# A convolutional attention layer: projection of the attention's output in f16 halves, the order around the turned quotient, and the next image's input loaded during the MLP

## The chip, the core and the metric

The kernel runs on one core of one Trainium2 chip. The metric is the device time of one execution in microseconds (us): 4820.01 before the change, the median of 3 runs (4816.23 to 4825.82). The work is split over TensorE (PE in the rows; PEld is its weight load), VectorE (DVE), ScalarE (ACT), GpSimd (POOL) and the DMA queue that SyncE (SP) feeds. Each engine works through its own list of instructions in order and is tied to the others by semaphores alone.

## What is computed

One layer of a network over four images of 256 channels and 64 x 64 pixels, all in f32 at its borders. Cut to what matters:

```python
B, C, H, W = 4, 256, 64, 64; HID = 4 * C; 8 heads of 32 channels
gn(x)     = (x - m) / sqrt(var + 1e-5)            # 32 groups of 8 channels, over the image
n1        = ln(g)                                 # layer norm over the channels, g = gn(x)
for r in (1, 2, 3):                               # dilations
    q, k, v = conv1x1(n1, qkv_r)                  # 256 -> 3 * 256
    o   = softmax(q . unfold3(k, r) * 32**-0.5) . unfold3(v, r)   # 9 neighbours a pixel and head
    t_r = g + (o @ proj_r + proj_b_r)
xc1       = relu(bn(conv1x1(g, tc_conv) + b))
pool      = relu(bn(conv1x1(mean(g), tc_pool)))   # one value a channel, broadcast
tr        = relu(bn(conv1x1(cat[xc1, t1, t2, t3, pool], tc_trans) + b))
h         = bn(gelu(conv1x1(ln(tr), c1) + b))     # 256 -> 1024
h         = bn(gelu(depthwise3x3(h) + b + h))
out       = x + tr + bn(conv1x1(h, c2) + b)       # 1024 -> 256
```

The kernel folds each `proj_r` into the part of `tc_trans` that reads `t_r` (`comp_w`), so that the attention's output needs one matmul. Where f32 accuracy is wanted from f16 matmuls, both operands are split in a high and a low half (`high = f16(x)`, `low = f16(x - high)`), and three products are summed: high by high, high by low, low by high.

## The kernel before

Everything below is written out by hand: every engine has its own block of code, and the waits (`wait_ge` on a semaphore, raised by `then_inc`) are the only order between engines. All of it stands in a loop over the four images, with one copy of the code for all four. An image goes through five stages.

**Group norm and pooling** (`group_norm` on VectorE, `gn_and_pool` on TensorE). SyncE loads the image into `g` (two DMAs of 2 MB), VectorE takes the statistics (L1153), TensorE and ScalarE turn them into a scale, and VectorE normalises `g` in place by two instructions of 4096 columns (L1173). Then come two groups of eight small f32 matmuls with VectorE's steps between and behind them (L774, L780), the pooled branch. TensorE does both groups ahead of the front stage.

**Front** (`front`). Eight chunks of 512 pixels: high half of `g` by ScalarE (L1407), low half by GpSimd (`input_low`, L686), centring matmuls (L799), variance, the convolution branch, and the layer norm's output as halves in `n1`. `g` then takes the running sum of the branches.

**Attention** (`attention` on each engine). The image is cut, for each dilation, in 8, 8 and 9 strips; a strip has 8 or 9 blocks of 8 x 8 queries and 10 x 10 keys: 209 blocks an image, in one order. Turn `n` of every engine's list deals with several blocks at different steps. On TensorE: scores of block n (L859), turning of the maxima of n-1 (L865), transposed scores of n-2 (L873, L876), turning of the quotient of n-6 (`turn_out`, L892), weighing of the values of n-5 (`weigh`, 12 matmuls, L886), and then at most one task (`make`): six matmuls for queries (q) or keys (k), L917, or twelve of half the width for values (v), L908. On ScalarE: the task's high half (L1485, L1491, L1496), copy of the maxima of n-1 (L1460), copy of the turned quotient of n-6 (`copy_out`, L1473), two exponentials of n-2 (L1453, L1454). On VectorE: maxima of n (L1231), the task's low half (L1253 to L1261), the reciprocal and the quotient of n-5 (`normalise`, L1236, L1241). On GpSimd: the low half of the weights (L670) and the gathering of keys (L658, L661).

When a strip's blocks are done, its output (`attn`, two buffers of one strip) is projected onto `g`: tasks of the kind "p", two a strip, at the strip's seventh and eighth block of the strip behind (`PROJECT_AT`). They stand on TensorE between the turning of the maxima and the transposed scores (L902, two f32 matmuls of 512 columns, which the trace shows as four), and VectorE adds the result (`add`, L1270). In 15 of the 25 strips the tasks of the eight blocks are q q k v k v P P (P is a projection step).

Buffers tie the turns together: the high weights `ph` have three buffers, so the exponentials of block n-2 wait until block n-5 is weighed; the turned quotient lies in the same bank as the output of the weighing two blocks later, so weighing n-5 waits until the quotient of n-7 is read. The tasks' results lie in two banks in turn.

**Layer norm 2** and the **MLP** (`layer_norm2`, `walk_mlp`): nine strips, the last of one row of pixels. The MLP's first matmuls (L998) read `n1`; those of the eighth strip are its last readers. SyncE loads the residual's rows and stores the output for each strip (`residual`).

## Time and profile before

| | |
|---|---|
| time, median of 3 runs | 4820.01 us |
| profiled execution | 4825.77 us |
| its span | 4823.9 us |
| TensorE busy | 4039.0 us, 84% |
| VectorE busy | 3663.3 us, 76% |
| ScalarE busy | 3079.5 us, 64% |
| GpSimd busy | 2915.8 us, 60% |
| blocks of attention, all images (exponentials' count) | 836 |
| attention of the second image, about | 1415 to 2020 us |
| change from the second to the third image | 2452.3 to 2494.8 us |

Busy shares are means over stages with different limits. In the rows the first number is the start in us from the span's start, the second how long the instructions lasted; what stands in brackets is the idle time of that engine ahead of it and what ended it. In a span where one engine waits for another, the later start tells more than the share. A matmul's length holds its way through the array, so a series of them is read by the distance of its starts.

### The profile page before, as it was taken

The page shows a single profiled execution, that of the slowest core. Times are in us where ns is not written, and L with a number is a line of the kernel's source. Part 1 is how long each engine was busy: PE and PEld are TensorE (multiplying, and loading weights), DVE is VectorE, ACT ScalarE, POOL GpSimd, SP SyncE. Part 2 cuts the span into 40 slices and gives each one's busy share as a digit, 9 for nine tenths or more (in the row PEclk, how much of TensorE's full clock was granted, in tenths as well). Part 3 has the DMA queues.
Part 4 walks back from the last instruction along what each step waited for, and adds up shares of the span by engine and source line. Part 5 has one row for each costly group of instructions (what it writes and reads, how often), then busy time and mean ns, then how long its engine had stood idle before and what let it go on. Part 6 is the DMA issues. An engine that isn't in the chain of part 4 may idle for free.

```text
span 4823.9 us, 113210 instructions
## 1 busy us (share of the span) xinstructions
PE 4039.0 (84%) x35576; PEld 2437.8 (51%) x35576; DVE 3663.3 (76%) x7343; ACT 3079.5 (64%) x5980; POOL 2915.8 (60%) x3717
## 2 busy tenths in 40 slices
PE   2889997799489999779948999978985799986897
PEld 1357765344236766534423667643332477764343
DVE  4767776699677777579966777758996677775898
ACT  0478887455248888745525888864553588885554
POOL 0357778466336777746623777865662377784665
PEclk6999999899699999989979999989997999998998
DMA  4044443000114444300011444420001244441000
GB/s 164 4 96 99 98 105 79 31 22 26 59 21 97 100 98 100 88 13 26 26 50 33 99 102 98 98 75 13 26 27 50 51 98 101 98 99 57 22 26 23
DMA packets 474252, 313.15 MB, mean 65 GB/s; under 512 B 264932, under 2 KB 453344, under 8 KB 470240
## 3 DMA queue, kind: packets, MB, share of 16 engines
q1 hardware_dynamic: 473696, 306.31, 24.9%
q8 instruction: 279, 4.57, 0.4%
q14 instruction: 277, 2.27, 0.2%
HBM read 148.18 MB, written 74.60 MB: 46 GB/s over the span
## 4 chain that ended last, share of the span: by engine, by line
PE 50%; ACT 18%; DVE 12%; issue 11%; POOL 4%; SPq 2%; DMA 2%; ACTq 0%; DVEq 0%; POOLq 0%
PE bank L1014 8%; PE bank L902 7%; PE bank L1027 6%; PE bank L998 6%; DVE bank L1350 4%; PE bank L917 4%; ACT work L1454 3%; ACT work L1453 3%; PE bank L886 3%; ACT room L1460 2%; ACT keys L1491 2%; ACT work L1496 2%; ACT work L1473 2%; PE bank L814 2%; PE bank L908 2%
## 5 line engine op out<-in xcount | busy, mean ns | idle before, releaser
L670 POOL TENSOR_TENSOR work<-work 100x512 f16<-100x512 f32 x836 | 966.4, 1156 | 550.5 <-ACT work L1454 509.3
L1350 DVE SCALAR_TENSOR_TENSOR bank<-keys,dw_w,bank 128x512 f32<-128x512 f32 (+2 forms) x1696 | 1175.2, 704 | 98.3 <-PE bank L1014 45.8
L917 PE MATMUL bank<-n,qkv_w 128*128 128x512 f16 x2352 | 582.0, 384 | 81.9 <-DVE keys L1253 41.3
L1231 DVE TENSOR_REDUCE mx<-bank 128x4 bf16<-128x400 f32 x836 | 480.7, 575 | 153.8 <-PE bank L859 135.7
L1014 PE MATMUL bank<-keys,room 128*128 128x512 f16 (+1 forms) x2304 | 544.5, 382 | 12.7 <-POOL keys L609 12.3
L1027 PE MATMUL bank<-room,keys 128*128 128x512 f16 (+2 forms) x1728 | 409.0, 377 | 157.8 <-POOL room L616 151.3
L1241 DVE TENSOR_TENSOR work<-bank,rec 64x128 f32<-64x128 f32 x1672 | 482.7, 289 | 40.5
L1460 ACT ACTIVATE room<-bank 4x512 f16<-4x512 bf16 x836 | 493.4, 590 | 22.3 <-PE bank L865 1.9
L1453 ACT ACTIVATE work<-bank 100x512 f16<-100x512 f32 x836 | 495.3, 593 | 15.0 <-PE bank L886 4.1
L658 POOL COPY work<-keys 128x400 f16<-128x400 f16 x836 | 443.9, 531 | 96.2 <-DVE keys L1253 96.2
L1454 ACT ACTIVATE work<-bank 100x512 f32<-100x512 f32 x836 | 498.3, 596 | 0.0
L1577 ACT ACTIVATE room<-bank,hvec 128x512 f16<-128x512 f32 (+2 forms) x288 | 184.3, 640 | 482.8 <-DVE bank L1350 474.2
L616 POOL TENSOR_TENSOR room<-room 128x512 f16<-128x512 f32 (+2 forms) x288 | 302.8, 1052 | 260.6 <-ACT room L1578 260.3
L886 PE MATMUL bank<-work 100*128 100x65 f16 x10032 | 447.0, 193 | 0.0
L661 POOL COPY work<-keys 64x400 f16<-64x400 f16 x836 | 443.7, 531 | 0.0
L886 PEld LDWEIGHTS bank<-work 100*128 100x128 f16 x10032 | 422.4, 98 | 9.9
L998 PE MATMUL bank<-n,work 128*128 (+1 forms) x1536 | 407.9, 406 | 20.8 <-DVE n L1307 20.8
L902 PE MATMUL bank<-work,comp_w 128*128 128x512 f32 x800 | 397.9, 622 | 2.1 <-ACT work L1473 1.8
L1473 ACT ACTIVATE work<-bank 128x128 f32<-128x128 f32 (+2 forms) x836 | 248.6, 297 | 229.9 <-PE bank L892 214.7
L1253 DVE TENSOR_TENSOR keys<-bank,keys 64x512 f16<-64x512 f32 x384 | 265.8, 692 | 151.7 <-ACT keys L1491 148.9
L1014 PEld LDWEIGHTS bank<-keys,room 128*128 128x128 f16 x2304 | 227.0, 99 | 293.1 <-POOL keys L609 18.0
L859 PE MATMUL bank<-work,room 96*128 96x100 f16 x3344 | 289.2, 208 | 88.3 <-ACT room L1460 53.2
(161 smaller groups left out, 7653.8 us busy)
## 6 DMA issues: line engine op xcount, KB each, us to landing
work<-vimg SPq DMA_DIRECT2D x836, 101.6 KB
vimg<-work SPq DMA_DIRECT2D x384, 130.0 KB, 2.6
room<-work SPq DMA_DIRECT2D x512, 64.0 KB, 2.0
room<-work SPq DMA_DIRECT2D x288, 72.0 KB, 2.1
g<-x_dram SPq DMA_DIRECT2D x8, 2048.0 KB, 10.1
room<-work SPq DMA_DIRECT2D x512, 32.0 KB, 2.0
room<-x_dram SPq DMA_DIRECT2D x56, 256.0 KB, 3.1
out_dram<-room SPq DMA_DIRECT2D x56, 256.0 KB, 2.2
```

Source lines behind the costliest of these rows:

```text
L670: nc.gpsimd.tensor_tensor(ph[n % 3][:, 1], pb[n % 3], ph[n % 3][:, 0], ALU.subtract).then_inc(weights_low, 1)
L886: last = mm(pv_out[n % 2][:, j * 65:(j + 1) * 65], ph[n % 3][:, s0, j * P:(j + 1) * P], vb[n % NV][:, s1, j, :], start=(m == 0), stop=(m = ...
L902: last = mm(to[:, :], comp_w[:, task.r - 1, hp, task.part * P:(task.part + 1) * P], attn[task.at % 2][:, hp].rearrange("p r w -> p (r w)") ...
L917: last = mm(to[:, :], qkv_w[:, s0, task.r - 1, k, col:col + P], n1[:, s1, k, y:y + (QB - 1) * r + 1:r, :], start=(m == 0), stop=(m == 5))
L998: last = mm(bank[3 + m % 2][:, :], c1_w[:, s0, k, j * P:(j + 1) * P], n1[:, s1, k, bass.ds(s * CH_ROWS + m // HT * CH_ROWS, CH_ROWS), :], ...
L1014: last = mm(tap_bank[j][:, k0 * W:k1 * W], diag[:, j, k, s0, :], hb16[j % 2][:, s1, k0:k1, k:k + W], start=(i + k == 0), stop=(i == 2 and ...
L1027: last = mm(bank[5 + t][:, k0 * W:k1 * W], c2_w[:, s0, j, t * P:(t + 1) * P], h2h[m % 2][:, s1, k0 * W:k1 * W], start=(j == 0 and i == 0), ...
L1241: last = v.tensor_tensor(an[q, n % 2], o_[q, :, HD * hp:HD * hp + HD], rec[q, n % 2, :].unsqueeze(2).to_broadcast([NQ, PAIRS, HD]), ALU.mult)
L1350: last = v.scalar_tensor_tensor(sums, win, dw_w[:, m, k:k + 1], sums, ALU.mult, ALU.add)
L1453: fn(ph[n % 3][:, 0], bank[4 + n % 2][0:NK, :], ACT.Exp, scale=HD ** -0.5)
L1454: fn(pb[n % 3], bank[4 + n % 2][0:NK, :], ACT.Exp, scale=HD ** -0.5).then_inc(exp_done, 1)
L1460: fn(qe[blk.strip.index % 2][MAXROW:MAXROW + PAIRS, :, blk.turn, :], bank[n % 2][MAXROW:MAXROW + PAIRS, 448:448 + P // 2].bitcast(BF16).un ...
```

## The change

Four things, in the words of the code:

1. `attn` and `comp_w` become f16 halves. ScalarE's `copy_out` writes the high half of the turned quotient, and a new instruction of VectorE, `low_out`, subtracts it from the bank and writes the low half; it waits for `at_copied` and raises `at_low`. It stands behind the low halves and the `add`, and ahead of `normalise`. A projection step becomes six f16 matmuls. `weigh` and the projection step now wait for `at_low`, where they waited for `at_copied`. Setup has three more subtractions of 512 columns.
2. On TensorE `turn_out` stands behind `weigh`.
3. On ScalarE `copy_out` stands behind the two exponentials.
4. The next image's input is loaded into the place of `n1` (`xs`), once the MLP's last reading of `n1` is done (`ahead`, in the eighth strip's `residual`); the first image's is loaded as before. The last image's SyncE code stands apart from the loop, as it loads nothing. The statistics read `xs`; the normalisation goes from `xs` to `g` in 16 instructions of 512 columns, and ScalarE starts on each chunk. The pooled means are ready ahead of that. TensorE's second group of pool matmuls (`pool_out`) comes behind the second chunk of the front, VectorE's last three steps of it (`branch_bias`) behind the front.

```diff
         def low_out(b, blk):                              # new, VectorE
+            dve.wait_ge(at_copied, nth(b, blk.index + 1))
+            v.tensor_tensor(in_strip(blk, 1), turned_out(blk), in_strip(blk, 0), ALU.subtract).then_inc(at_low, 1)
...
         def attention(b):                                 # VectorE
-                for n in range(NB + 5):
+                for n in range(NB + 6):
...
                     if n in PROJECT_BY_BLOCK:
                         add(b, FIND["p", 0, *PROJECT_BY_BLOCK[n]])
+                    if 0 <= n - 6 < NB:
+                        low_out(b, BLOCKS[n - 6])
                     if 0 <= n - 5 < NB:
                         normalise(b, n - 5)
...
         def weigh(b, n):                                  # TensorE
-                pe.wait_ge(at_copied, nth(b, max(n - 1, 0)))
+                pe.wait_ge(at_low, nth(b, max(n - 1, 0)))
...
                 if task.kind == "p":
-                    pe.wait_ge(at_copied, nth(b, STRIPS[task.at].blocks[-1].index + 1))
-                    for hp in range(2):
-                        last = mm(to[:, :], comp_w[:, task.r - 1, hp, task.part * P:(task.part + 1) * P],
-                                  attn[task.at % 2][:, hp].rearrange("p r w -> p (r w)"), start=(hp == 0), stop=(hp == 1))
+                    pe.wait_ge(at_low, nth(b, STRIPS[task.at].blocks[-1].index + 1))
+                    for m, (s0, s1, hp) in enumerate(terms):
+                        last = mm(to[:, :], comp_w[:, s0, task.r - 1, hp, task.part * P:(task.part + 1) * P],
+                                  attn[task.at % 2][:, s1, hp].rearrange("p r w -> p (r w)"), start=(m == 0), stop=(m == 5))
...
+                    if 0 <= n - 5 < NB:
+                        weigh(b, n - 5)
                     if 0 <= n - 6 < NB:
                         turn_out(b, n - 6)
-                    if 0 <= n - 5 < NB:
-                        weigh(b, n - 5)
...
         def attention(b):                                 # ScalarE
+                    if 0 <= n - 2 < NB:
+                        exps(b, n - 2)
                     if 0 <= n - 6 < NB:
                         copy_out(b, BLOCKS[n - 6])
-                    if 0 <= n - 2 < NB:
-                        exps(b, n - 2)
...
+            def input_in(b):                              # SyncE
+                for t in range(CT):
+                    sp.dma_start(xs[:, t, :], xv[b, :, t, :]).then_inc(x_in, 16)
-            def residual(b, s, k0, k1):
+            def residual(b, s, k0, k1, ahead=False):
...
+                if ahead:
+                    sp.wait_ge(c1_ready, (b + 1) * NCH * HT + START)
+                    input_in(b + 1)
...
         def group_norm(b):                                # VectorE
-                        last = v.bn_stats(st[:, t, c, :], g[:, t, c * CHUNK:(c + 1) * CHUNK])
+                        last = v.bn_stats(st[:, t, c, :], xs[:, t, c * CHUNK:(c + 1) * CHUNK])
...
-                v.tensor_tensor(pin, mv[:, :, 0], gm, ALU.subtract)
-                for t in range(CT):
-                    last = v.tensor_scalar(g[:, t, :], g[:, t, :], gr[:, t:t + 1], gnb[:, t:t + 1], ALU.mult, ALU.subtract)
-                step(last)
-                v.tensor_tensor(pg, pin, gr, ALU.mult).then_inc(g_ready, 1)
+                step(v.tensor_tensor(pin, mv[:, :, 0], gm, ALU.subtract))
+                v.tensor_tensor(pg, pin, gr, ALU.mult).then_inc(pg_ready, 1)
+                for c in range(NCH):
+                    for t in range(CT):
+                        cols = slice(c * CHUNK, (c + 1) * CHUNK)
+                        last = v.tensor_scalar(g[:, t, cols], xs[:, t, cols], gr[:, t:t + 1], gnb[:, t:t + 1], ALU.mult, ALU.subtract)
+                    last.then_inc(g_ready, 1)
```

The change moves instructions on three engines inside a block. On TensorE, from a strip's first projection step to the second one, before (L873 and L876 are the transposed scores, L892 the turning, L886 the weighing):

```order
L902 MATMUL bank<-work,comp_w 128x512 x2
L873 MATMUL bank<-room,work 100x128 x4
L876 MATMUL bank<-room,work 100x128 x4
L892 MATMUL bank<-matc,work 128x128
L886 MATMUL bank<-work 128x65 x12
L856 REGISTER_ALU
L859 MATMUL bank<-work,room 128x100 x4
```

And in the same place now (L925 is the projection step, L909 the weighing, L915 the turning):

```order
L925 MATMUL bank<-work,comp_w 128x512 x6
L896 MATMUL bank<-room,work 100x128 x4
L899 MATMUL bank<-room,work 100x128 x4
L909 MATMUL bank<-work 128x65 x12
L915 MATMUL bank<-matc,work 128x128
L879 REGISTER_ALU
L882 MATMUL bank<-work,room 128x100 x4
```

The projection step has six matmuls for two, and the turning went behind the weighing. On ScalarE, one key block, before (L1491 keys' high half, L1460 copy of the maxima, L1473 copy of the turned quotient, L1453 and L1454 the exponentials):

```order
L1491 ACTIVATE keys<-bank 64x8x64 x2
L1459 REGISTER_ALU
L1460 ACTIVATE room<-bank 4x4x128
L1473 ACTIVATE work<-bank 128x16x8
L1453 ACTIVATE work<-bank 100x512
L1454 ACTIVATE work<-bank 100x512
```

And now (L1533, L1504, L1497, L1498, L1516 in that order of roles, the copy of the turned quotient last):

```order
L1533 ACTIVATE keys<-bank 64x8x64 x2
L1503 REGISTER_ALU
L1504 ACTIVATE room<-bank 4x4x128
L1497 ACTIVATE work<-bank 100x512
L1498 ACTIVATE work<-bank 100x512
L1516 ACTIVATE work<-bank 128x16x8
```

The same instructions, with the copy behind both exponentials.

## Rows read from the trace of the kernel before

**Rows 1.** Timeline, TensorE: first P steps of strips (start, us, engine, line)

```profile
1602.59 1.98 PE L902 MATMUL bank<-work,comp_w 128*128 128x512 f32 x4
...
1961.15 1.95 PE L902 MATMUL bank<-work,comp_w 128*128 128x512 f32 x4
...
1981.84 1.95 PE L902 MATMUL bank<-work,comp_w 128*128 128x512 f32 x4
```

**Rows 2.** Timeline, all engines, second image: a key block, then a P step

```profile
1576.03 0.53 PE L886 MATMUL bank<-work 100*128 100x65 f16 x12
...
1576.40 1.46 PE L917 MATMUL bank<-n,qkv_w 128*128 128x512 f16 x6
...
1576.73 0.59 ACT L1453 ACTIVATE work<-bank 100x512 f16<-100x512 f32 x1
...
1577.21 0.60 ACT L1454 ACTIVATE work<-bank 100x512 f32<-100x512 f32 x1
...
1577.69 0.35 PE L859 MATMUL bank<-work,room 96*128 96x100 f16 x4
...
1577.89 1.21 ACT L1491 ACTIVATE keys<-bank 64x512 f16<-64x512 f32 x2
...
1577.94 0.39 PE L873 MATMUL bank<-room,work 128*100 128x128 f16 x4
...
1578.38 0.28 PE L892 MATMUL bank<-matc,work 128*128 128x128 f32 x1
...
1578.50 0.53 PE L886 MATMUL bank<-work 100*128 100x65 f16 x12
...
1579.13 0.59 ACT L1460 ACTIVATE room<-bank 4x512 f16<-4x512 bf16 x1
...
1579.13 1.40 DVE L1253 TENSOR_TENSOR keys<-bank,keys 64x512 f16<-64x512 f32 x2 [0.48 <-ACT keys L1491]
...
1579.74 0.28 ACT L1473 ACTIVATE work<-bank 128x128 f32<-128x128 f32 x1
...
1580.57 0.18 DVE L1236 RECIPROCAL rec<-bank 128x4 f32<-128x4 f32 x1
...
1580.59 1.98 PE L902 MATMUL bank<-work,comp_w 128*128 128x512 f32 x4
...
1580.78 0.59 DVE L1241 TENSOR_TENSOR work<-bank,rec 64x128 f32<-64x128 f32 x2
...
1582.41 0.39 PE L873 MATMUL bank<-room,work 128*100 128x128 f16 x4
```

**Rows 3.** Timeline, all engines: end of the second image, start of the third

```profile
2415.44 1.46 PE L998 MATMUL bank<-n,work 128*128 128x512 f16 x6
...
2451.69 0.60 DVE L1367 SCALAR_TENSOR_TENSOR room<-room,small 128x64 f32<-128x64 f32 x2
...
2452.34 1.28 ACT L1394 ACT_TABLE_LOAD   x1 [2.21 <-issue]
...
2469.51 9.59 DVE L1153 BATCH_NORM_STATS2 work<-g 128x6 f32<-128x512 f32 x16 [17.21 <-DMA g<-x_dram]
...
2482.36 4.73 DVE L1173 TENSOR_SCALAR g<-g,ps 128x4096 f32<-128x4096 f32 x2
...
2487.41 2.19 ACT L1407 ACTIVATE room<-g 128x512 f16<-128x512 f32 x4 [5.63 <-DVE ps L1175]
...
2488.81 4.20 POOL L686 TENSOR_TENSOR room<-g,room 128x1024 f16<-128x1024 f32 x2 [27.21 <-ACT room L1407]
...
2493.08 1.87 PE L780 MATMUL bank<-ps,room 128*128 128x1 f32 x8 [3.80 <-DVE ps L1180]
...
2494.81 3.57 PE L799 MATMUL bank<-room,centre 128*128 128x512 f16 x8
```

**Rows 4.** Timeline: end of the front stage, fourth image, VectorE and GpSimd

```profile
3780.54 7.78 POOL L710 MEMSET room<- 128x9216 f32 x1 [1.67 <-PE bank L833]
...
3781.60 7.33 DVE L1214 CAST n<-work 128x512 f16<-128x512 f32 x2
```

More of the change, by code:

```diff
@@ L578, in _ @@
                 residual(b, 0, 1, CH_ROWS)
-                with sp.Fori(1, NCH) as s:
+                with sp.Fori(1, NCH - 1) as s:
                     residual(b, s, 0, CH_ROWS)
+                residual(b, NCH - 1, 0, CH_ROWS, ahead=not last)
                 residual(b, NCH, 0, 1)
+            input_in(0)
+            with sp.Fori(0, B - 1) as b:
+                image(b, False)
+            image(B - 1, True)
             sp.wait_ge(out_sent, B * TAIL_STRIPS * CT * 16 + START)
@@ L1594, in _ @@
                 walk_mlp(act, b, tail)
-SETUP_LINKS = 17
+SETUP_LINKS = 18
 def constants():
```

51 lines of the change are left out of this document (32 added, 19 removed).

## The prediction

> **What bounds the kernel now.** I read the page first (TensorE is busiest, ScalarE, VectorE and GpSimd follow, so no engine bounds alone), then the 40 slices, where the same pattern comes back four times, and then the timeline of one strip of blocks and of one change of image, since the diff touches these two places.
>
> Attention is a pipeline over 209 blocks an image. One block is one turn of every engine's list, with the making of keys, values and queries (each at most one a block) and two projection steps a strip between them. 15 of the 25 strips have the pattern q q k v k v P P, 3 have it with a ninth block, 5 are q q, four blocks without a task, P P, one block without; the first and last are special. A strip of the first kind returns after 22.00 us, one of the last kind after 20.69 [rows 1]. The rows of a key block and the P step behind it [rows 2] give the steps. TensorE: weighing to making 0.37, six matmuls of making 1.29, scores and turning of the maximum 0.25, transposed scores 0.44, turning of the quotient 0.12 (1578.38 to 1578.50; I use 0.11 where it now stands ahead of the making), P step 1.82 (1580.59 to 1582.41). ScalarE: starts 1.49 after the making started, 1.24 for keys, 0.61 for the maximum's copy (a query's or value's copy has the same 512 columns, also 0.61), 0.48 for each exponential. VectorE: low halves of keys 1.44, reciprocal 0.21, quotient 0.59. An engine that waited starts 0.03 to 0.06 behind the end of what it waited for: ScalarE 0.03 after the making, TensorE's P step 0.06 after VectorE's key halves (1580.53 to 1580.59).
>
> Does this explain 22.00? Turning to turning: two query blocks are TensorE alone, 2 x 2.47 = 4.94. The key block goes over 0.12 + 0.37 + 1.49, copy 1.24, low halves 1.44, quotient 0.86 (with the 0.06) = 5.52 for two blocks. The next two: 0.12 + 0.37 + 1.49 + 1.24 + 1.40 + 0.06 = 4.68 to the P step (it waits for the bank that the key block used), then 1.82 + 0.44 = 6.94. The second P: 0.12 + 0.37 + 0.25 + 1.82 + 0.44 = 3.00. Back to the first turning of the next strip by weighing, 0.12 + 0.57, and quotient 0.86: 1.55. Sum 21.95. So the method holds, and TensorE sets most, but not all, of the path.
>
> **The change part by part.**
>
> *Attention.* The P step falls from 1.82 to six f16 matmuls at the making's pace, 1.29. In each block VectorE gets one subtraction of 128 x 128 from PSUM. The quotient's instructions are also 128 columns each and take 0.59 for two [rows 2], so 0.29. Its ends are far: a reciprocal of 4 columns took 0.18, a key plane of 512 columns 0.70. I take 0.29, the row with its very columns.
>
> What matters is where it stands. It waits for the copy of the turned quotient, which now stands behind both exponentials; the exponentials wait for the weighing that frees their buffer (three buffers: block n-2 behind the weighing of n-5); the next weighing waits for the low part, as the bank is shared. That closes a ring inside one block: weighing and wake 0.57 (0.53 + 0.04), exponentials 0.96, copy 0.32 with the wake, low part 0.29, wake 0.06 = 2.20. Before, the copy stood ahead of the exponentials, and there was no such ring. Behind the waiting low part VectorE's reciprocal and quotient are queued, so the turning gets late too, and on TensorE the making stands behind the turning.
>
> The longest path through q q k v k v P P then has four legs, turning to turning:
> - first query: 0.11 + 1.49, ScalarE 0.61 + 0.61 + 0.96 + 0.32, low part 0.29, quotient 0.86 = 5.25;
> - first key: the same with 1.24 for 0.61 = 5.88;
> - second key: 0.11 + 1.49 + 1.24 + 0.61 + 0.96 + 0.32 + 0.29 + 0.06 = 5.08 to the P step, which waits for the low part of the last block of the strip before (seven blocks back, so the one just made), then 1.29 + 0.44 + 0.37 = 7.18;
> - second P: 0.11 + 0.25 + 1.29 + 0.44, then 0.57 + 0.96 + 0.32 + 0.29 + 0.86 = 5.09.
>
> Sum 23.40 against 22.00: 1.40 more a strip, although the two P steps alone are 1.06 shorter. In q q . . . . P P . (weighing to weighing): second query 0.37 + 0.11 + 1.49 + 0.61 + 0.61 + 0.96 + 0.32 + 0.29 + 0.06 = 4.82; two rings 4.40; ring and first P 2.20 + 1.29 + 0.44 = 3.93; second P 2.46; one ring 2.20; the last with the first query's making 3.00 + 2.09 = 5.09. Sum 22.90 against 20.69: 2.2 more. Per image 18 x 1.40 + 5 x 2.2 = 36; the first and last strips are left at nothing. Four images: +145 us.
>
> *The two projection steps that end an image's attention* save 2 x 0.53 and stand behind one more low part, 0.29 and its wake 0.06: -0.7, -3 in four images.
>
> *Change of image* [rows 3]. Last residual ends 2452.29, first centring matmul 2494.81: 42.5 us. The next input now lands during the last strips. Left are: going back to the loop's start, 2.2 (ScalarE's table load shows 2.21 without a wait; VectorE's own return was covered by the transfer, and that cover is gone), statistics to normalisation 12.85, two more steps of two columns ahead of it, 0.4 (a start-up of 0.2 each, as the reciprocal's), the first chunk as two instructions of 512 columns (4.73 for 8192 columns makes 0.30, and some 0.06 to start), 2 x 0.36, ScalarE to GpSimd 1.40 + 0.05, low part 4.20 / 2, wake 0.06: 19.8. It saves 22.7. The second group of pool matmuls (1.87 and some 0.3 of gaps) goes into the front stage, where TensorE has work without a break, so 2.2 comes back: 20.5, three times, 61.5. The first image has nothing to hide its input behind: 25.3 from its landing becomes 17.6, less 2.2, less three subtractions of 512 columns at setup (0.70 each): 3.4. Together -65. The chunks 1 to 7 of the normalisation run beside GpSimd's first low parts and are needed 11 us later; nothing for that.
>
> One thing could eat from this. Two casts of VectorE (512 columns each) beside GpSimd's memset took 7.33 us and ended with the memset (7.78) [rows 4]. GpSimd clears the keys with such a memset just where the statistics would now run, from some 1 us behind the last residual. If they were held likewise, 6.6 us would be lost at three changes, 20 us. The other end is nothing; no row has statistics beside a memset. I take nothing, as they go at 0.6 us for 512 columns, half the pace of the normalisation (0.30), so they are not of the fast kind, and keep the 20 for the range. The Trainium skill ("GPSIMD Engine Reference", section Specifications) says that the interfaces to SBUF are shared and that GpSimd contends with VectorE instructions in a two-port mode or with two inputs from SBUF. By that rule the casts are held, as the rows show, and the statistics with their one input are not; the sum would be the same.
>
> **Sum.** The profiled execution took 4825.8 us (span 4823.9): 4825.8 + 145 - 3 - 65 = 4903. The median of the runs, 4820.0, lies 5.8 below, so 4898.
>
> **Rivals.**
> - *The ring has slack and TensorE decides (faster).* For it: TensorE is the busiest, the making starts without a gap in most blocks, and turnings that waited for VectorE now have the weighing ahead of them. Then a strip saves 1.06, 18 x 1.06 x 4 = 76 us on top of 67: 4677. It turns on the low part being done before TensorE comes to the next weighing, that is the ring under TensorE's block. Against: a block without a task has 0.25 + 0.44 + 0.12 + 0.37 = 1.18 us of TensorE work, the ring 2.20; and with a making the detour over ScalarE (5.25 for two blocks) is longer than 4.94.
> - *Both effects cancel in attention*, the legs being each some 0.35 too long: 4820 - 67 = 4753.
> - *The input isn't hidden, or the statistics are held.* The wait for the input was 17.2 us [rows 3], 15 beyond the loop's return; three times 45: 4943; with the memset alone 4918. Against: the making of the MLP's last strip, which frees the place, ends some 35 us before the image does (2416.9 and 2452.3), and what is left of that wait, after the loop's return, is under half of this.
>
> **How the numbers follow.** Forecast (attention slower by 80 to 200 us, change of image as summed) 0.72; input not hidden or statistics held, on top of it, 0.10; rival of TensorE 0.10; cancelled 0.06; the rest 0.02. Slower ends at 0.78, as a part of the forecast's lower tail could fall short of the 67 us given back; within 0.2% (which is about what a measurement tells from no change) 0.04; faster 0.18. The range: 0.05 either way on the low part changes 4 low parts a strip (7 in the empty kind) by 22 us in all; 0.1 on each leg's wakes 40 us. With the held statistics 4960 above; below, 4780 reaches halfway to the cancelled case. What is left out is TensorE's rival, the cancelled case and a little above.
>
> **What would show it.** In the profile after: P steps 22.00 apart now 23.4 apart, and 20.69 now 22.9; the low part's line waits for the copy of the turned quotient some tens of us in all, TensorE's turning waits for VectorE's quotient far more than before, not less; P steps of six matmuls of 1.3 us; the exponentials wait for the weighing; 18 to 20 us from the last residual to the first centring, without a wait for the input; the statistics 9.6 us long. Wrong I would be if P steps come under 22.0 us apart, or if VectorE's low part starts without a wait.

## The result, and the profile after

The median of four runs is 5049.64 us (5044.87 to 5056.41); the kernel before took 4818.39 us beside it (four runs). The ratio is 1.0478, with a 95% interval of 1.0460 to 1.0496: slower by 231 us, where 80 were forecast, and above the range. The direction came out as told, and so did the ring that makes the loss; the size of the attention's loss did not.

The profiled executions can be cut at the turnings of the maxima of each image (first and last block), which gives attention and what lies around it:

| us | before | after | difference | forecast |
|---|---|---|---|---|
| profiled execution | 4825.8 | 5044.9 | +219.1 | +77 |
| start to the first image's attention | 273.4 | 265.6 | -7.8 | -3.4 |
| attention, four images | 550.2, 553.6, 553.0, 550.3 | 619.1, 623.4, 622.8, 623.4 | +281.6 | +145 |
| between two attentions, three times | 632.1, 634.3, 633.4 | 613.1, 615.4, 613.0 | -58.3 | -63.6 |
| last attention to the end | 443.7 | 447.1 | +3.4 | -0.7 |

Attention is where the time went. The second image's, by kinds of strips (sums of the differences to before, in us; each strip from its first turning of maxima to the next strip's):

| strips | before | after less before | forecast |
|---|---|---|---|
| first | 23.0 | -0.1 | 0 |
| 18 with keys, values and two P steps | 407.0 | +32.6 (1.81 each) | 18 x 1.40 = 25.2 |
| 5 with four blocks without a task ("empty") | 106.0 | +30.2 (6.0 each) | 5 x 2.2 = 11.0 |
| last | 17.6 | +7.1 | 0 |
| all | 553.6 | +69.8 | +36.2 |

The parts of the page of the kernel after that answer to the table shown of before: span, busy time (share of the span, count), and three groups (line, engine, operation, tiles, count; busy us, mean ns of one; idle time ahead of it and what ended most of it):

```profile
span 5043.0 us, 114604 instructions
...
PE 4150.0 (82%) x35976; PEld 2514.0 (50%) x35976; DVE 3864.4 (77%) x8238; ACT 3100.6 (61%) x5980; POOL 2921.7 (58%) x3717
...
L1497 ACT ACTIVATE work<-bank 100x512 f16<-100x512 f32 x836 | 499.2, 597 | 413.7 <-PE bank L909 401.0
...
L1285 DVE TENSOR_TENSOR work<-bank,work 128x128 f16<-128x128 f32 (+2 forms) x836 | 271.1, 324 | 498.0 <-ACT work L1516 492.0
L909 PE MATMUL bank<-work 100*128 100x65 f16 x10032 | 465.8, 197 | 192.3 <-DVE work L1285 188.2
```

TensorE's share fell from 84% to 82%. Of the 219 us its idle time took 108 (784.9 to 893.0) and its busy time 111 (4039.0 to 4150.0), although six f16 matmuls of a P step take less time than the f32 ones did: part of its work ran at a lower clock, as shown below. The three groups are the ring of the prediction, one edge each: VectorE's low part (L1285) waits for ScalarE's copy (L1516), the weighing (L909) for the low part, the first exponential (L1497) for the weighing. Before, the first exponential waited 4.1 us for the weighing in all.

The ring itself, in an empty strip of the second image. Timeline of all engines, kernel after (start us, length us, engine, line):

```profile
2064.67 0.53 PE L909 MATMUL bank<-work 100*128 100x65 f16 x12 [0.75 <-DVE work L1285]
...
2065.30 0.60 ACT L1497 ACTIVATE work<-bank 100x512 f16<-100x512 f32 x1 [0.56 <-PE bank L909]
...
2065.79 0.59 ACT L1498 ACTIVATE work<-bank 100x512 f32<-100x512 f32 x1
...
2066.27 0.39 ACT L1516 ACTIVATE work<-bank 128x128 f16<-128x128 f32 x1
...
2066.69 0.37 DVE L1285 TENSOR_TENSOR work<-bank,work 128x128 f16<-128x128 f32 x1 [0.91 <-ACT work L1516]
...
2067.21 0.82 PE L909 MATMUL bank<-work 100*128 100x65 f16 x12 [0.69 <-DVE work L1285]
```

From one weighing to the next 2.54 us, by starts: weighing and wake 0.63 (I had 0.57), the two exponentials 0.97 (0.96), copy and wake 0.42 (0.32), low part and wake 0.52 (0.35). Ahead of that second weighing TensorE idles 0.69 us. Before, ScalarE was the bound in such a strip, with the copy ahead of the exponentials. Chain of waits, kernel before (start us, us, what):

```profile
1927.45 0.34 ACT work L1473
1927.79 0.42 ACT work L1453
1928.22 0.48 ACT work L1454
...
1928.72 0.29 ACT room L1460
...
1929.34 0.34 ACT work L1473
```

The copy (L1473), the exponentials and the copy of the maxima follow one another, and this block took 1.89 us.

Two things made the empty strips longer than the prediction's ring of 2.20 gives: the low part and the copy are longer in dilation 3, of which all five empty strips are, and the matmuls are slower there in part of the time. The lengths, by windows of the lines' view with shapes kept apart: an early stretch (dilation 1), a middle one (dilation 2), and a late one (dilation 3), kernel after (busy us, mean ns of one):

```profile
L1285 DVE TENSOR_TENSOR work<-bank,work 128x128 f16<-128x128 f32 x34 | 9.9, 292 | 16.0 <-ACT work L1516 15.9
L1516 ACT ACTIVATE work<-bank 128x128 f16<-128x128 f32 x33 | 9.3, 281 | 0.0
...
L1516 ACT ACTIVATE work<-bank 128x128 f16<-128x128 f32 x34 | 11.4, 334 | 0.0
L1285 DVE TENSOR_TENSOR work<-bank,work 128x128 f16<-128x128 f32 x34 | 10.8, 317 | 16.2 <-ACT work L1516 15.8
...
L1516 ACT ACTIVATE work<-bank 128x128 f16<-128x128 f32 x21 | 8.2, 389 | 1.7 <-PE bank L915 1.7
L1285 DVE TENSOR_TENSOR work<-bank,work 128x128 f16<-128x128 f32 x21 | 7.9, 374 | 21.3 <-ACT work L1516 21.2
```

Both instructions write every r-th pixel column, in f16, and the low part also reads the high half with that step. The low part grows 292, 317, 374 ns, the copy 281, 334, 389. Before, the copy wrote f32 and took 346 ns in the late stretch:

```profile
L1473 ACT ACTIVATE work<-bank 128x128 f32<-128x128 f32 x15 | 5.2, 346 | 7.1 <-PE bank L892 6.8
```

The clock. Busy time of each engine in four of the empty strips and the last one, kernel after (stretch, its length, PE, PEld, DVE, ACT, POOL busy with counts, granted clock, DMA share, GB/s), then the first two empty strips of before:

```profile
1960.30:1988.80 28.50, 23.24 (x263) 16.16 (x261) 17.64 (x57) 18.76 (x42) 20.15 (x29) 0.82 0.30 70
1988.80:2015.70 26.90, 22.46 (x263) 16.37 (x261) 16.08 (x50) 18.75 (x42) 18.12 (x27) 0.81 0.29 66
2015.70:2042.30 26.60, 21.37 (x263) 15.13 (x260) 16.85 (x55) 18.77 (x42) 19.19 (x28) 0.94 0.31 71
...
2070.70:2096.60 25.90, 21.38 (x257) 15.85 (x255) 15.60 (x49) 17.99 (x41) 17.50 (x26) 0.80 0.30 69
2096.60:2121.20 24.60, 20.04 (x217) 15.71 (x218) 13.12 (x42) 15.40 (x34) 15.37 (x21) 0.65 0.12 31
```

```profile
1885.70:1909.30 23.60, 19.64 (x257) 14.44 (x255) 14.99 (x44) 18.64 (x43) 20.79 (x31) 0.93 0.42 97
1909.30:1930.30 21.00, 18.18 (x260) 13.74 (x258) 14.99 (x44) 17.93 (x42) 17.20 (x26) 1.00 0.39 88
```

Every empty strip of the kernel after is below full clock. The mean over a strip does not give its length by itself (28.5 us at 0.82, 26.9 at 0.81). The clock falls to 1.2 GHz in part of each strip, where TensorE has been waiting in the ring. Before, one of the five empty strips had such a fall too (0.93) and took 23.7 us where its neighbours took 20.6 to 21.0, so the 106.0 us of before in the table above hold some 3 us of it. The Trainium skill ("TensorE: Matmul & The Clock Gate", section A second HAM failure mode: psum-queue depth-cycling) says that frequent short pauses between groups of matmuls are enough to make the clock swing between its two levels. The trace agrees: the pauses ahead of the weighing were 0.7 us, not a long stop. In the second image's strips with keys and values the clock stayed at 1.00, though TensorE also waited up to 0.94 us ahead of a P step there; no run here shows where the limit lies. The second weighing of the rows above stands at the lower level (0.82 for 0.53 us), as do this P step and these six matmuls of making; the P step between them is at the higher (timeline of TensorE, kernel after):

```profile
2055.84 2.72 PE L925 MATMUL bank<-work,comp_w 128*128 128x512 f16 x6 [1.17 <-DVE work L1285]
...
2060.39 1.46 PE L925 MATMUL bank<-work,comp_w 128*128 128x512 f16 x6
...
2068.09 2.60 PE L940 MATMUL bank<-n,qkv_w 128*128 128x512 f16 x6
```

### The profile page after: what moved, and what is told of

It is laid out like the page before. It is cut to its first block, busy times and chain, and to the rows that moved or that the text cites. A ratio compares the mean times of both kernels' runs of the same rounds, so it can differ in the third digit from the quotient of the medians.

```text
span 5043.0 us, 114604 instructions
## 1 busy us (share of the span) xinstructions
PE 4150.0 (82%) x35976; PEld 2514.0 (50%) x35976; DVE 3864.4 (77%) x8238; ACT 3100.6 (61%) x5980; POOL 2921.7 (58%) x3717
## 3 DMA queue, kind: packets, MB, share of 16 engines
q1 hardware_dynamic: 473696, 306.31, 23.9%
## 4 chain that ended last, share of the span: by engine, by line
PE 51%; ACT 19%; DVE 13%; issue 12%; POOL 2%; DMA 1%; SPq 1%; DVEq 0%; ACTq 0%; POOLq 0%
PE bank L940 8%; PE bank L1037 7%; PE bank L925 6%; PE bank L1050 6%; PE bank L1021 6%; ACT work L1497 4%; DVE bank L1394 4%; PE bank L909 4%; ACT work L1498 4%; ACT work L1516 3%; ACT room L1504 2%; ACT keys L1533 2%; PE bank L915 2%; DVE work L1285 2%; PE bank L835 2%
## 5 line engine op out<-in xcount | busy, mean ns | idle before, releaser
L1497 ACT ACTIVATE work<-bank 100x512 f16<-100x512 f32 x836 | 499.2, 597 | 413.7 <-PE bank L909 401.0
L1285 DVE TENSOR_TENSOR work<-bank,work 128x128 f16<-128x128 f32 (+2 forms) x836 | 271.1, 324 | 498.0 <-ACT work L1516 492.0
L909 PE MATMUL bank<-work 100*128 100x65 f16 x10032 | 465.8, 197 | 192.3 <-DVE work L1285 188.2
L909 PEld LDWEIGHTS bank<-work 100*128 100x128 f16 x10032 | 395.2, 100 | 242.4 <-issue 239.1
L1504 ACT ACTIVATE room<-bank 4x512 f16<-4x512 bf16 x836 | 493.4, 590 | 20.4
L1498 ACT ACTIVATE work<-bank 100x512 f32<-100x512 f32 x836 | 494.2, 591 | 0.0
L925 PE MATMUL bank<-work,comp_w 128*128 128x512 f16 x1200 | 323.4, 410 | 91.9 <-DVE work L1285 91.9
L940 PEld LDWEIGHTS bank<-n,qkv_w 128*128 128x128 f16 x2352 | 232.4, 101 | 291.0 <-issue 61.8
L1050 PEld LDWEIGHTS bank<-room,keys 128*128 128x128 f16 x1728 | 156.8, 102 | 369.7 <-POOL room L635 187.4
```

The source lines that it names most:

```text
L909: last = mm(pv_out[n % 2][:, j * 65:(j + 1) * 65], ph[n % 3][:, s0, j * P:(j + 1) * P], vb[n % NV][:, s1, j, :], start=(m == 0), stop=(m = ...
L925: last = mm(to[:, :], comp_w[:, s0, task.r - 1, hp, task.part * P:(task.part + 1) * P], attn[task.at % 2][:, s1, hp].rearrange("p r w -> p ...
L940: last = mm(to[:, :], qkv_w[:, s0, task.r - 1, k, col:col + P], n1[:, s1, k, y:y + (QB - 1) * r + 1:r, :], start=(m == 0), stop=(m == 5))
L1050: last = mm(bank[5 + t][:, k0 * W:k1 * W], c2_w[:, s0, j, t * P:(t + 1) * P], h2h[m % 2][:, s1, k0 * W:k1 * W], start=(j == 0 and i == 0), ...
L1497: fn(ph[n % 3][:, 0], bank[4 + n % 2][0:NK, :], ACT.Exp, scale=HD ** -0.5)
L1498: fn(pb[n % 3], bank[4 + n % 2][0:NK, :], ACT.Exp, scale=HD ** -0.5).then_inc(exp_done, 1)
```

## The experiments

Each of the ten was timed beside the kernel before, on the same chip. First the question whether the copy behind the exponentials makes the loss, then what the size is made of.

**The copy ahead again.** Only item 3 of the change is undone.

```diff
+                    if 0 <= n - 6 < NB:
+                        copy_out(b, BLOCKS[n - 6])
                     if 0 <= n - 2 < NB:
                         exps(b, n - 2)
-                    if 0 <= n - 6 < NB:
-                        copy_out(b, BLOCKS[n - 6])
```

> The changed kernel with ScalarE's copy of the turned quotient put back ahead of the two exponentials; all else as changed (f16 halves, low part on VectorE, turning behind the weighing, input loaded ahead). Theory R (the ring weighing, exponentials, copy, low part, weighing, and the detour of the same kind over a making): ring and detour are cut, a plain strip returns after 21.5 us (changed: 23.71, before: 22.0), attention is some 11 us an image shorter than before, the kernel 4710 us (4680 to 4760). Rival L (VectorE's extra instruction in each block costs its time wherever the copy stands): strips stay at 23 us or more, the kernel at 4950 or more. Rival S (it is the turning behind the weighing that hurts): stays near 5050.

Measured: 4733.64 us, 0.9831 [0.9813, 0.9850] of before. The whole loss of 231 us is gone and 84 us are gained. The second image's attention is 7.4 us shorter than before; its 18 strips 0.27 less each, the empty ones 0.7 less. From the lists of waits (engine, line, whom it waited for: us in total, times, longest), this kernel:

```profile
ACT work L1516 <- PE bank L915: 220.0, 227, 1.7
DVE work L1285 <- ACT work L1516: 146.0, 386, 1.7
```

The wait of 492.0 us is 146.0, and neither the exponentials nor the weighing appear near the head of the list. An empty strip of it runs at the full clock and is 20.7 long, with ScalarE busy for 18.18 us of it, where the kernel after has 18.75 in 26.9:

```profile
1873.70:1894.40 20.70, 18.32 (x263) 13.64 (x260) 16.81 (x54) 18.18 (x43) 18.96 (x28) 1.00 0.40 95
```

**The copy behind, in the kernel before.** The same swap the other way, and nothing else:

```diff
-                    if 0 <= n - 6 < NB:
-                        copy_out(b, BLOCKS[n - 6])
                     if 0 <= n - 2 < NB:
                         exps(b, n - 2)
+                    if 0 <= n - 6 < NB:
+                        copy_out(b, BLOCKS[n - 6])
```

> The kernel before with one edit: ScalarE's copy of the turned quotient behind the two exponentials; f32 projection, no low part. Theory R: a shorter ring of the same kind (weighing, exponentials, copy, quotient's turning one block later) holds already: a plain strip 22.7 us instead of 22.0, some 20 us an image, the kernel 4900 us (4870 to 4930). Rival L: the order alone costs nothing, 4820 us within 0.3%.

Measured: 4960.14 us, 1.0295 [1.0278, 1.0313], 143 us slower, and 30 us above the upper end of what was expected. So the swap costs without any low part: before, the weighing waited for the copy itself, which closes the same ring less 0.29. Of the second image's attention, +28.7: 0.87 in each of the 18 strips, 2.3 in each empty one, 1.7 in the last. The edge that closes it, from its list of waits:

```profile
ACT work L1453 <- PE bank L886: 357.9, 433, 4.2
```

Between the kernel with the copy ahead and the kernel after, the same swap costs 316 us. Those two have the halves with their low part and the early input, but also the turning behind the weighing, so the 173 us between the two prices are not the low part's alone. The last experiment has a pair with the turning where it stands here.

**The input's part alone.** Item 4 with the attention of before (f32 `attn`, order of before):

```diff
-                    if 0 <= n - 6 < NB:
-                        low_out(b, BLOCKS[n - 6])
...
-                pe.wait_ge(at_low, nth(b, max(n - 1, 0)))
+                pe.wait_ge(at_copied, nth(b, max(n - 1, 0)))
...
-                    for m, (s0, s1, hp) in enumerate(terms):
+                    for hp in range(2):
```

> The changed kernel with the attention of before (f32 projection, both old orders, no low part, comp_w in f32): only the input loaded ahead, the normalisation in chunks and the pooled branch behind the front's second chunk. Theory: 19.5 us less at each of three changes of image and some 5 in the first, 4755 us (4745 to 4765). Rival M (the early load or the later pool matmuls cost in the MLP or the front what the change of image gives): 4800 or more, and then the excess of the changed kernel in attention would be smaller than the 280 us I take it for.

Measured: 4748.59 us, 0.9851 [0.9835, 0.9868]: 69 us gained, for the 65 of the prediction. Of the second image's 25 strips 17 are those of before within 0.1 us; seven differ by 0.3 to 0.7 us, to either side, and one empty strip that had taken 23.7 us there takes 20.7 here, as its clock did not fall. This gives a clean measure for the attention of before: empty strips of 20.66 us, four times, and 20.07.

**Four buffers for the weights.** This takes one edge out of the ring (`ph` alike, and GpSimd's wait): the exponentials of block n-2 need the weighing of n-6 instead of n-5.

```diff
-        pb = [work[0:NK, o + i * 512:o + (i + 1) * 512] for i in range(3)]
+        pb = [work[0:NK, o + i * 512:o + (i + 1) * 512] for i in range(4)]
...
-                act.wait_ge(pv_ready, nth(b, max(n - 2, 0)))
-                fn(ph[n % 3][:, 0], bank[4 + n % 2][0:NK, :], ACT.Exp, scale=HD ** -0.5)
+                act.wait_ge(pv_ready, nth(b, max(n - 3, 0)))
+                fn(ph[n % 4][:, 0], bank[4 + n % 2][0:NK, :], ACT.Exp, scale=HD ** -0.5)
```

> The changed kernel with four instead of three buffers of high and f32 weights, so that the exponentials of a block wait for the weighing of the block before the one they wait for now; order as changed (copy behind the exponentials). Theory R: this takes the one-block ring of 2.2 to 2.4 us away but leaves the detour over a making. Plain strips 23.2 to 23.5 (from 23.71), empty strips from 27 to some 22, so that TensorE idles less there and its granted clock comes back from 0.76 to over 0.9: 4930 us (4890 to 4970). Rival (the exponentials don't decide, VectorE's list does): 5050 us within 1%.

Measured: 4893.57 us, 1.0153 [1.0136, 1.0170]: 156 us of the loss come back by this edge alone. Waits of this kernel:

```profile
DVE work L1285 <- ACT work L1516: 357.1, 636, 1.7
ACT work L1497 <- PE bank L899: 197.0, 206, 3.5
...
PE bank L909 <- DVE work L1285: 137.4, 279, 1.0
```

The exponential is now ended by the transposed scores (L899), its own operand, no longer by the weighing. Empty strips fall from +6.0 each to +1.3 and the last from +7.1 to +0.6, but the 18 others only from 1.81 to 1.33. By the prediction's legs the path there is the detour over a task, in which making, ScalarE's copy of the result, the exponentials and only then the copy of the turned quotient follow each other; a fourth buffer does not shorten that. This part is argued from the code's order and from the 1.33 us that are left.

**Four buffers and the copy ahead.** The edit above and that of the first experiment:

```diff
-                act.wait_ge(pv_ready, nth(b, max(n - 2, 0)))
+                act.wait_ge(pv_ready, nth(b, max(n - 3, 0)))
...
+                    if 0 <= n - 6 < NB:
+                        copy_out(b, BLOCKS[n - 6])
                     if 0 <= n - 2 < NB:
                         exps(b, n - 2)
-                    if 0 <= n - 6 < NB:
-                        copy_out(b, BLOCKS[n - 6])
```

> The changed kernel with the copy ahead of the exponentials and four buffers of weights: is there anything left of the ring once the copy is back? By the legs there is not: 4733 us, as with the copy ahead alone, within 0.4%. If the exponentials' wait for the weighing still holds part of the blocks, 4700 or less.

Measured: 4739.01 us, 0.9830 [0.9814, 0.9847], the same as with the copy ahead alone (0.9831). With the copy ahead the third buffer is enough. So both edits cure one illness, and the copy's place is the cheaper and fuller cure.

**More matmuls where TensorE waits.** In the last seven strips each block without a task does its score matmuls four times; the results are the same, only TensorE is kept busier. It asks how much of the late strips' loss is the clock.

```diff
-                for j in range(PAIRS):
-                    last = mm(bk[:, j * NK:(j + 1) * NK],
...
+                late = t_ >= len(STRIPS) - 7 and not BY_BLOCK.get(n) and n not in PROJECT_BY_BLOCK
+                for _ in range(4 if late else 1):
+                    for j in range(PAIRS):
+                        last = mm(bk[:, j * NK:(j + 1) * NK],
...
```

> The changed kernel; in the last seven strips' blocks without a task TensorE forms the scores four times instead of once (the same values into the same bank), 12 more matmuls of 100 columns, some 0.55 us in a block in which TensorE waits over a second. Theory C (in these strips the ring leaves TensorE idle, the granted clock falls to 0.65 to 0.94, and each P step, making and weighing at half clock lengthens the path again): although work is added, the clock stays near 1.0 and the empty strips fall from 26.6 to 28.5 us to some 24.2 (the legs with this strip's copy of 0.39 and low part of 0.375); the kernel 4990 us (4970 to 5020). Rival N (the clock falls but its price is none; the length of these strips has another cause): they stay at 26.6 or grow by the added work, 5050 or more.

Measured: 5016.70 us, 1.0409 [1.0391, 1.0426], 33 us back, at the upper end of what was expected. Windows of its five empty strips begin so (columns as above):

```profile
1960.30:1985.30 25.00, 21.57 (x323) 16.73 (x321) 16.85 (x54) 18.76 (x42) 19.16 (x28) 1.00 0.33 76
1985.30:2011.90 26.60, 23.16 (x322) 17.61 (x320) 16.80 (x54) 18.77 (x42) 19.10 (x28) 0.94 0.30 71
```

More work on TensorE made the kernel faster: 24.9 to 26.6 us for 25.8 to 28.5, and the strips at clock 1.00 take 24.9 to 25.0. This is where the clock's share is shown and not only argued: at least 10.6 us of the second image's attention (623.4 to 612.8), of which 7.3 are the five empty strips and 3.3 the last one, which went from 24.6 us at 0.65 to 21.4 at 1.00. At least, as the clock still fell in some strips.

**Writing without steps.** The copy and the low part write eight neighbouring columns of each row of pixels in place of every r-th column (the projection then reads values in wrong places, with the same matmuls):

```diff
-            return attn[st_.index % 2][:, s, :, :, blk.col + blk.skip * st_.r:blk.col + (QB - 1) * st_.r + 1:st_.r]
+            i = min(blk.turn, 7) * QB
+            return attn[st_.index % 2][:, s, :, :, i + blk.skip:i + QB]
```

> The changed kernel with the copy of the turned quotient and its low part written to eight neighbouring columns in all strips, where dilations 2 and 3 write every second or third column (so the projected values lie in wrong places; the number of elements is the same). Theory W (the write with a step in f16 costs: copy 0.28, 0.33, 0.39, low part 0.29, 0.32, 0.375 for dilations 1, 2, 3): both fall to the values of dilation 1, strips of dilation 2 go from 24.0 to 23.7 us, those of dilation 3 with keys from 26.8 to some 25.8, the ring from 2.42 to 2.20. Empty strips lose 1.1 at least; more where the clock comes back with it. The kernel 5000 us (4960 to 5015). Rival: the lengths come from something else than the step (from the bank's reading), no change, 5050.

Measured: 4965.21 us, 1.0298 [1.0281, 1.0315]: 84 us back, more than the 50 or so that the lengths alone gave. The two lines keep their length in the late stretch, and all five empty strips run at the full clock; here the second:

```profile
L1286 DVE TENSOR_TENSOR work<-bank,work 128x128 f16<-128x128 f32 x20 | 5.8, 292 | 14.5 <-ACT work L1517 14.5
L1517 ACT ACTIVATE work<-bank 128x128 f16<-128x128 f32 x20 | 5.6, 280 | 0.0
```

```profile
1965.40:1989.30 23.90, 19.61 (x263) 14.04 (x260) 16.83 (x54) 17.89 (x42) 19.11 (x28) 1.00 0.34 78
```

So the two causes are not independent. The stepped writes lengthen the ring by 0.19 us a block (0.108 the copy, 0.082 the low part); with them the clock falls in every empty strip, without them it stays at 1.00 in all five and in the last strip. That it is TensorE's longer waiting which brings the fall is argued from this pair and from the filled kernel above. Without the steps the empty strips are +12.3 us together, where 11.0 were forecast; but against the kernel with the input alone, whose clock did not fall, they are +15.7, 3.1 each.

**Both, no steps and more matmuls.** The two edits together:

```diff
+                for _ in range(4 if late else 1):
...
+            return attn[st_.index % 2][:, s, :, :, i + blk.skip:i + QB]
```

> Both edits at once: eight neighbouring columns in all strips (wrong places again) and the scores formed four times in the late blocks without a task. If stride and clock are all that was missing in my sum, the empty strips come to 23.1 us, which is what the legs give with the short instructions at full clock, and the kernel to 4935 us (4910 to 4965). If something else is missing, the empty strips stay above 24.

Measured: 4951.05 us, 1.0263 [1.0246, 1.0280]. In attention the filling adds nothing to the kernel without steps (the second image 44.4 us above before, against 45.2), as its clock was full already; the empty strips are 23.9 as there, not the 23.1 expected. That is 0.8 us a strip which the sum of lengths doesn't hold; the legs below place most of it. The intervals of the two kernels just miss each other, but their four attentions differ by 0.7 us in the profiled executions (2396.4 and 2397.1), while the three stretches between attentions differ by 7.3 (1841.3 and 1848.6): what separates them lies outside the strips that the filling touches, and isn't read further.

**Both orders back.** Copy and turning where they stood before, the halves and the input kept (the copy's edit is that of the first experiment). It asks what moving the turning behind the weighing is worth by itself.

```diff
-                    if 0 <= n - 5 < NB:
-                        weigh(b, n - 5)
                     if 0 <= n - 6 < NB:
                         turn_out(b, n - 6)
+                    if 0 <= n - 5 < NB:
+                        weigh(b, n - 5)
```

> The changed kernel with both orders of before: on ScalarE the copy ahead of the exponentials, on TensorE the turning ahead of the weighing; f16 halves, low part and early input stay. It shows what the move on TensorE is worth by itself, against the kernel with only the copy put back (4733.6 us, plain strips 21.45). Legs: the turning again waits for VectorE's quotient with the weighing behind it, which costs 0.37 where it waits and gives back nothing: plain strips 22.1 to 22.2, as many as before the change, the kernel 4765 us (4745 to 4790). Rival: the move is worth nothing, 4734 us within 0.3%.

Measured: 4754.60 us, 0.9867 [0.9851, 0.9884]. Its plain strips of dilation 1 take 21.75 us, where 22.1 to 22.2 were expected. Against the kernel with only the copy ahead, which has the turning behind, this is 21 us slower (in medians; the intervals just miss each other). So the turning's move was a gain. It shows in TensorE's list of waits, where the kernel with the copy ahead has no such entry of this size:

```profile
PEld bank L915 <- DVE work L1278: 208.9, 309, 1.3
PE bank L915 <- DVE work L1278: 163.3, 301, 1.2
```

**The fourth corner: turning ahead, copy behind.** Of the kernel after, only the turning is put back.

```diff
+                    if 0 <= n - 6 < NB:
+                        turn_out(b, n - 6)
                     if 0 <= n - 5 < NB:
                         weigh(b, n - 5)
-                    if 0 <= n - 6 < NB:
-                        turn_out(b, n - 6)
```

> The changed kernel with the turning put back ahead of the weighing, and the copy left behind the exponentials. If the ring is what I say, this makes a longer one through every block: quotient and wake 0.86, turning 0.11, weighing and wake 0.57, exponentials 0.96, copy 0.32 to 0.43, low part 0.29 to 0.38 = 3.1 to 3.3 us, whatever the block's task: plain strips 26 us, empty ones 29 to 31, TensorE's clock falls there, the kernel 5350 us (5280 to 5500). Rival L (load of VectorE and ScalarE, not order): 5050 us within 1.5%.

Measured: 5488.82 us, 1.1391 [1.1372, 1.1410], 139 us above the 5350 expected and inside its bounds. Its waits:

```profile
DVE work L1285 <- ACT work L1516: 901.1, 736, 2.7
ACT work L1497 <- PE bank L909: 832.1, 655, 4.4
...
PE bank L915 <- DVE work L1278: 511.5, 612, 2.6
```

With the turning ahead of the weighing the reciprocal and the quotient join the ring: low part, quotient, turning, weighing, exponentials, copy. The 18 strips lose 5.4 us each, the empty ones 12.9, and the mean granted clock is 0.877 for 0.920. The two moves are thus not two effects that add: with the copy ahead the turning's place is worth 21 us, with the copy behind 439. Read the other way, with the turning ahead of the weighing the copy's swap costs 143 us in the kernel before and 734 here (4754.60 to 5488.82), where the halves and the low part are in the ring.

## Why the prediction missed

**The mechanism** of the ring stands. The ring of exponentials, copy, low part and weighing was named, with its wait of each member on the one before. Two of its edges were cut, the copy's place behind the exponentials and the buffer that ties the exponentials to the weighing, and both gave time back. No run takes the low part alone out of it.

**The failed step is the size of the attention term**, 36 us an image, measured 69.8 (four images 281.6 for 145). By its own parts:

- *The 18 strips*, 1.40 each, measured 1.81, 7.4 us an image short. The P steps of dilation 1 stand 23.70 apart (forecast 23.4, before 22.00), those of dilation 2, 24.0. Of the difference 0.17 a strip are the stepped writes (1.64 without them). The other 0.24, spread over four legs, are of the size of the wakes, which I took as 0.03 to 0.06 each and which is 0.15 ahead of the second weighing in the rows of the ring; that they are it is argued, not itemised. Two P steps of dilation 2, timeline of TensorE, kernel after, second image:

```profile
1774.73 1.45 PE L925 MATMUL bank<-work,comp_w 128*128 128x512 f16 x6 [0.93 <-DVE work L1285]
...
1798.73 1.46 PE L925 MATMUL bank<-work,comp_w 128*128 128x512 f16 x6 [0.94 <-DVE work L1285]
```

- *The five empty strips*, 2.2 each, measured 6.0: 19.2 us an image short, the largest part, and 22.5 short (6.7 each) against strips of before whose clock did not fall. I took durations of dilation 1 [rows 2], whose writes are not stepped, for strips that are all of dilation 3, though before's strips of both dilations stood in the same rows [rows 1]; and I took the clock as full. The unstepped kernel, at full clock, still has +3.1 each for 2.2. Its second empty strip, 23.88 us for the 22.90 of the sum, can be read leg by leg from weighing to weighing: second query 5.37 (forecast 4.82), two rings 4.54 (4.40), ring and first P 4.02 (3.93), second P 2.49 (2.46), one ring 2.35 (2.20), the last with the first query's making 5.11 (5.09). Over half of the missing 0.98 is the second query: ScalarE starts 1.72 behind the making for 1.49, and its high halves take 0.80 for 0.61, as they are three instructions of 192 columns in dilation 3 and one of 512 in dilation 1. Timeline of the unstepped kernel, that leg:

```profile
1968.16 0.78 ACT L1539 ACTIVATE work<-bank 128x192 f16<-128x192 f32 x3
```

- *The first and last strips*, "left at nothing". The first is nothing; the last costs 7.1 us an image. Seven of its nine blocks have no task, so it is little but rings, and was the very place where the ring would cost most. Without a reason, "left at nothing" was no estimate. Its mean clock was 0.65.
- *The low part at 0.29* was right in dilation 1 (0.292), and 0.37 in dilation 3. My bounds for it (0.18 and 0.70) held it. What I had not bounded was the copy, which had a row (0.28) and changed its output type in the change: 0.28 in dilation 1 and 0.39 in dilation 3, where it had been 0.35 already before.

An image's 33.6 us too few are therefore 19.2, 7.1 and 7.4; of 69.8, the unstepped kernel shows 45.2, at full clock, and the 24.6 beyond are stepped writes with the clock's fall that goes with them. The range took 22 and 40 us for errors of lengths; a slower clock was not among its terms at all. The rivals gave no better: TensorE's rival (4677) and the cancelled case (4753) both lie below a kernel that came out slower, the input's load was hidden, and the statistics weren't held.

**Change of image.** Last residual to first centring matmul, second to third image, kernel after (timeline of all engines):

```profile
2565.49 0.47 DVE L1411 SCALAR_TENSOR_TENSOR room<-room,small 128x64 f32<-128x64 f32 x2
2566.28 1.28 ACT L1439 ACT_TABLE_LOAD   x1 [2.35 <-issue]
2567.13 8.27 POOL L719 MEMSET keys<- 128x9800 f32 x1 [2.72 <-issue]
2568.86 9.59 DVE L1179 BATCH_NORM_STATS2 work<-n 128x6 f32<-128x512 f32 x16 [2.90 <-issue]
...
2584.41 4.55 POOL L705 TENSOR_TENSOR room<-g,room 128x1024 f16<-128x1024 f32 x2 [9.01 <-ACT room L1451]
...
2586.83 1.46 PE L820 MATMUL bank<-room,centre 128*128 128x512 f16 x3 [2.85 <-POOL room L705]
```

The centring starts at 2586.83, 20.9 us behind the last residual (2565.96); the forecast was 19.8 and the sign given 18 to 20, so it is 0.9 outside. VectorE's return to the loop's start takes 2.9, not the 2.2 that I had from ScalarE [rows 3], and GpSimd's low part 4.55, not 4.20. There is no wait for the input. The statistics take 9.59 us beside the memset, as long as before [rows 3], while two casts beside such a memset had been held to its end [rows 4]: the choice to take nothing held. The gain between two attentions is 19.4 us on average, forecast 21.2; the first image's is 7.8, forecast 3.4, which stays open. Behind the last attention 3.4 us were lost, where I had 0.7 gained by the last P steps; this stretch took 442.3 to 448.3 us in the profiled executions of the ten kernels above, 442.3 in the one with only the copy ahead, so the 3.4 can't be put down to any part of the change.

**The signs, one by one.** P steps of strips with keys and values are 23.70 us apart in dilation 1 and 24.0 in dilation 2, for 23.4; empty strips are 25.8 to 28.5 us long for 22.9. The low part waits for the copy: yes, 492.0 us in all, where I wrote "some tens". P steps of six matmuls of 1.3 us: yes at the higher clock level (1.46 with the way through the array), 2.72 at the lower. The exponentials wait for the weighing: yes, 401.0. TensorE's turning waits for VectorE's quotient far more than before: no. Waits of the kernel after:

```profile
PEld bank L915 <- DVE work L1278: 73.7, 365, 1.7
```

It was 106.0 for the weight load of that line and 73.6 for its matmul before. The argument that the quotient gets late behind the waiting low part was sound, but the weighing stands ahead of the turning and waits for the same low part, so TensorE's wait is booked there (188.2). A wait is not doubled where two instructions in a row wait for one late engine.

## What to carry to other kernels

When an instruction is moved to the end of an engine's turn, look for a path from it back to the instruction that it was moved behind, through buffers and banks; if it closes in one block, its members add up in every block, and here one copy of 0.3 us put back ahead was worth 316 us. Take durations from the stretch for which the sum is made, of the same type and step of the output. Strips with the least work are where such a ring costs most (here 6.0 and 7.1 against 1.8 us), and if TensorE then waits in them, its clock is a term of its own.

The kernel with the halves, the turning behind the weighing and the early input, but with the copy ahead of the exponentials, beats both others: 4733.64 us, 0.9831 of before.

## What the runs showed of the hardware

- Copies by ScalarE of 128 x 128 from PSUM to f16 took 281, 334 and 389 ns with steps of 1, 2 and 3 elements in the output, subtractions by VectorE, whose f16 input is stepped too, 292, 317 and 374. With the steps taken out both were back at 280 and 292. To f32 the copy took 278, 282 and 345 before. The Trainium skill ("SBUF — State Buffer", section Door 1: The DMA port swizzle) says that bf16, two bytes an element as f16 is, can be stepped by up to 8 elements without loss; for these f16 outputs the runs differ, and the measurement decides.
- TensorE's granted clock fell to parts at 1.2 GHz (0.80 to 0.94 over an empty strip, 0.65 over the last) where it paused some 0.7 us in each block, and stayed at 1.00 where the ring was shorter (the unstepped kernel's strip of 23.9 us). Extra matmuls on an engine with 82% busy time gave back 33 us.
- Going back to the start of the loop over the images cost 2.35 us on ScalarE, 2.72 on GpSimd and 2.90 on VectorE, each without a wait that the profile shows.
